# GpSimd takes the last group's roots and one scatter without a target ahead of its loop of result scatters

**Profiler page.** The page is one execution under the profiler, slowest core; times in us unless marked ns, Lnnn a source line. Parts: engine busy times, 40 slices in busy tenths (PEclk is TensorE's granted clock), DMA queues, the critical chain, the costliest instruction groups (busy, mean ns, idle before and its releaser), DMA issues.

```text
span 846.9 us, 15748 instructions
## 1 busy us (share of the span) xinstructions
PE 791.4 (93%) x4542; PEld 654.9 (77%) x4542; DVE 729.4 (86%) x2311; ACT 520.2 (61%) x1028; POOL 484.3 (57%) x496
## 2 busy tenths in 40 slices
PE   6999999999999999999999999999999899999291
PEld 4777787787887788788788788788988789999130
DVE  5889989999989998998998998988897578887398
ACT  4776776685686686677668577565544344455064
POOL 3565528536634833842753563364777777777464
PEclk9999999999999999999999999999999899999697
DMA  9325101300300210220130000031323443331483
GB/s 314 133 75 175 50 1 39 112 1 27 124 1 17 83 53 7 75 70 1 36 116 1 26 27 0 14 96 55 96 80 90 129 115 101 89 101 57 157 300 139
DMA packets 55810, 67.40 MB, mean 80 GB/s; under 512 B 9259, under 2 KB 36625, under 8 KB 55600
## 3 DMA queue, kind: packets, MB, share of 16 engines
q1 hardware_dynamic: 46160, 48.70, 18.4%
q0 software_dynamic: 8704, 16.93, 5.6%
q10 hardware_dynamic: 864, 0.76, 0.3%
HBM read 44.12 MB, written 23.28 MB: 80 GB/s over the span
## 4 chain that ended last, share of the span: by engine, by line
PE 76%; DVE 9%; POOL 5%; issue 3%; DMA 3%; SPq 2%; ACT 1%; POOLq 0%; ACTq 0%; DVEq 0%
PE bank L586 11%; PE bank L588 10%; PE bank L587 10%; PE bank L601 8%; PE bank L604 8%; PE bank L621 4%; PE bank L809 3%; PE bank L678 2%; PE bank L663 2%; PE bank L679 2%; PE bank L773 2%; POOL result L562 2%; PE bank L642 2%; DVE stat L1308 1%; PE bank L758 1%
## 5 line engine op out<-in xcount | busy, mean ns | idle before, releaser
L465 POOL TENSOR_TENSOR halves<-h,halves 128x512 fp32r<-128x512 f32 x80 | 103.7, 1296 | 193.7 <-ACT halves L836 192.8
L480 POOL DMA_INDIRECT dispatched<-payload,slots x128 | 131.0, 1024 | 34.2 <-issue 33.0
L899 ACT ACTIVATE r_sb<-bank,bias_rz 128x512 f32<-128x512 f32 x80 | 54.8, 686 | 110.3 <-PE bank L588 110.3
L957 ACT ACTIVATE adj_raw<-bank 128x512 f32<-128x512 f32 x72 | 43.0, 597 | 100.3 <-PE bank L760 100.3
L586 PE MATMUL bank<-halves,w_hh_hi 128*128 128x512 f32 x240 | 95.4, 397 | 2.6 <-DVE w_fused_lo L1219 1.3
L836 ACT ACTIVATE halves<-bank 128x256 fp32r<-128x256 f32 (+1 forms) x188 | 93.1, 515 | 7.7 <-PE bank L737 7.0
L588 PE MATMUL bank<-halves,w_hh_hi 128*128 128x512 f32 x240 | 95.0, 396 | 0.0
L587 PE MATMUL bank<-halves,w_hh_lo 128*128 128x512 f32 x240 | 94.8, 395 | 0.0
L458 POOL TENSOR_TENSOR norm<-norm,exponent 128x4 f32<-128x4 f32 x48 | 63.1, 1314 | 47.7 <-DVE norm L1006 24.5
L601 PE MATMUL bank<-edges_all,halves 128*128 128x512 f32 x320 | 90.0, 403 | 0.0
L915 ACT ACTIVATE n_sb<-t_sb,cols 128x256 f32<-128x256 f32 x160 | 72.6, 501 | 24.1 <-DVE t_sb L1196 23.6
(11 more groups left out here) (215 smaller groups left out, 2278.1 us busy)
## 6 DMA issues: line engine op xcount, KB each, us to landing
adj_raw<-in_adj SPq DMA_DIRECT2D x16, 1024.0 KB, 5.2
adj_raw<-dispatched SPq DMA_DIRECT2D x120, 65.0 KB, 1.9
payload<-in_L_ffn_w SPq DMA_DIRECT2D x8, 512.0 KB, 4.0
edges_all<-result SPq DMA_DIRECT2D x16, 256.0 KB, 3.5
x<-in_x SPq DMA_DIRECT2D x1, 3072.0 KB, 13.1
dispatched<-payload,slots POOLq DMA_INDIRECT x128, 2.4
adj_raw<-result SPq DMA_DIRECT2D x8, 256.0 KB, 5.0
payload<-result SPq DMA_DIRECT2D x8, 256.0 KB, 5.1
```

The lines of the kernel that those rows point to most:

```text
L465: pool.tensor_tensor(h_lo[s], h[s][:, :], h_hi[s].bitcast(FP32), ALU.subtract).then_inc(h_lo_ready, 1)
L480: pool.indirect_dma_start(out=dispatched[:, :], out_offset=bass.IndirectOffsetOnAxis(ap=slots[s][:, n:n + 1], axis=0), in_=payload[s][:, n ...
```

**Old kernel.**

| what | value |
|---|---|
| time, median of 3 (lowest to highest) | 850.77 us (849.45 to 851.13) |
| the profiled execution's own time | 848.69 us |
| its span in the profile | 846.9 us |
| busy: TensorE / VectorE / GpSimd | 93% / 86% / 57% of the span |
| loop of pairs, by GpSimd's scatters of results | 580.0 to 792.4 us |
| GpSimd's scatters in all | 128 of tokens, 144 of results |

**Task.**

```python
x = x + _L0_gnn_ref(_layernorm(x), adj, ...)     # per layer: agg = A^T (h W); h = GRU(agg, h)
x = x + _L0_ffn_ref(_layernorm(x), gate_w, ...)

def _L0_ffn_ref(x, ...):
    topk_vals, topk_idx = jax.lax.top_k(x @ gate_w + gate_b, 2)
    topk_w = jax.nn.softmax(topk_vals)
    h = jax.nn.relu(einsum(x, w1) + b1); expert_out = einsum(h, w2) + b2
    y = x + sum(topk_w * expert_out[topk_idx])
    return (y - mean(y)) / sqrt(var(y) + EPS) * gamma + beta
```

**Modification.** GpSimd makes both roots of the last group ahead of its loop over the pairs instead of after the scatters of pairs 1 and 3. Between the two roots it runs one scatter of the 128 padding rows, whose indices are all out of bounds, and it waits for that scatter's semaphore only after the loop. VectorE makes the statistics and moments of the last group's first sequence at the end of the recurrence's last step, and those of its second sequence in unit 1 of the loop, instead of in units 2 to 5.

```diff
+        LAST_STATS = (9, "b")
-        LAST_VECTOR = {2: ["stats 0"], 3: ["moments 0"], 4: ["stats 1"], 5: ["moments 1"],
+        LAST_VECTOR = {1: ["stats 1", "moments 1"],
...
-        LAST_RSTD = {1: 0, 3: 1}
+        REHEARSED = 16
...
-                if p in LAST_RSTD:
-                    rstd2_of(G - 1, LAST_RSTD[p])
                 if p in LAST_SEND:
                     send_rows(G - 1, *LAST_SEND[p])
 
+            rstd2_of(G - 1, 0)
+            pool.wait_ge(consts_set, CONSTS)
+            pool.indirect_dma_start(
+                out=result[:, :], out_offset=bass.IndirectOffsetOnAxis(ap=pad[:, D + 1:D + 2].bitcast(U32), axis=0),
+                in_=pad[:, 0:D], in_offset=None, bounds_check=K * T - 1, oob_is_err=False).then_inc(rehearsed, 16)
+            rstd2_of(G - 1, 1)
             pairs(pool, send_results)
+            pool.wait_ge(rehearsed, REHEARSED)
...
+                if last and (k, at) == LAST_STATS:
+                    post_stats(G - 1, 0)
+                    post_moments(G - 1, 0)
```

More of the change, by code:

```diff
@@ L227, in build @@
         hid_t_done, hid_hi_ready, hid_lo_ready, down_done, res_part, res_ready = (sem(n) for n in ("hid_t_done", "hid_hi_ready", "hid_lo_ready", "down_done", "res_part", "res_ready"))
+        rehearsed = sem("rehearsed")
         res_sent = [sem(f"res_sent{u}") for u in range(SLOTS)]
```

**After the run.** Run time stayed within half a per cent, up by 0.33%.

The changed kernel took 853.50 us (median of 8, 851.53 to 854.37), the kernel before 850.94 us on the same chip (median of 8): a ratio of 1.0033 with a 95% interval of 1.0021 to 1.0046. It is slower, by about 2.6 us in the medians. The profiled execution took 853.53 us, with a span of 851.8 us. The one profiled of the kernel before, 848.69 us, lies 2.2 us under the median beside it, so the two spans differ by more than the medians do.

A forecast was written before the change was run, and what follows sets the result against it. GpSimd looked like the limit from first scatter to last, but not all along; VectorE's result near 612.5 us was taken to set the end. -0.8 + 0.4, about -0.4 us, gave 850.4 us, range 848.0 to 852.2.

The forecast's parts named there:

- GpSimd's 4.9 us: GpSimd's scatter stream: about 4.9 us taken out, not expected to reach the end, since GpSimd waits for VectorE near 613 us.
- The 2.08 us without work behind GpSimd's first scatter: Unexplained gap behind GpSimd's first scatter: taken out of the scatter stream, 1.8 us (2.08 less the usual 0.30).
- 0.8 us are gained: ScalarE's 0.77 us wait for the first root before the payload goes; TensorE and VectorE move up at most as much.
- 0.4 us are lost to the statistics at the loop's start: Statistics and moments moved to the very first units: 0.4 us of delay at the low part of pair 1's hidden values.
- The way to the slower side: Statistics blocks, nearly 3 us, delay TensorE's first down-projections, carried through pair 11 at 613 us: about 852.2 us; slower 0.16.

The follow-up runs named there:

- the empty scatter alone: The kernel before, with only the scatter of padding rows added ahead of GpSimd's loop; 852.07 us, ratio 1.0016 (0.9999 to 1.0033).

**Why the prediction was wrong.**

The main cause of the measured 2.6 us is where VectorE's statistics went. Those of the last group's first sequence stand at the end of the recurrence's last step now, ahead of a small subtraction for which TensorE waits before it can transpose the next rows. TensorE stood idle for 1.45 us, its granted clock fell from 1.00 to 0.50, and it worked at half speed for 6 us. With VectorE's part of the change alone the kernel took 853.23 us, and 850.33 before on the same chip; with the whole change, but the statistics of each sequence placed a unit later (a unit is one round of the loop over the pairs), it took 850.52 us there.

The delay is best seen at pair 11's first scatter, where GpSimd waits for VectorE's result. On the profiles' own clocks it stands at 616.39 us, and at 613.32 before. Counted from the last transposes that TensorE makes ahead of the stretch in question, it is 3.14 us late. The steps of the prediction, each told in short in italics:

- *GpSimd's 4.9 us don't reach the end, because it waits for VectorE at pair 11.* Right, and for the reason given. In the changed kernel GpSimd waited 1.95, 1.03 and 1.11 us for VectorE before pairs 8, 9 and 11. With VectorE's part alone, where GpSimd still had the roots in its loop, it waited 0.83 us at pair 11 and came there no later: 3.10 us behind the kernel before, and 3.14 with the whole change.
- *The 2.08 us without work behind GpSimd's first scatter are taken out.* Only by name. With the empty scatter alone, 3.05 us of idle time stood ahead of the first scatter, and the second came 4.64 us after the end of the first result, where it was 3.96 before. In the changed kernel the first result ended at 581.72 us and its scatter started at 585.06, 3.34 us later; before it was 0.9 us. It didn't matter in the changed kernel, since GpSimd caught up.
- *0.8 us are gained, because ScalarE no longer waits for a root.* The wait went, as forecast, but little of it shows at pair 11. With the statistics a unit later and all of GpSimd's part kept, the payload started 0.66 us earlier than before and pair 11 came 0.28 us earlier (both counted from those transposes); the time's ratio was 0.9997 with an interval of 0.9985 to 1.0009. That run has the statistics in units 1 and 2, so the 0.28 us holds their cost there too.
- *0.4 us are lost to the statistics at the loop's start.* This is the step that failed: the term measured about 3.1 us at pair 11 (3.10 with VectorE's part alone) and 2 to 3 us in time. It was wrong in two ways. First, I looked for the harm at the hidden low part of pair 1, which had 1.48 us of idle time ahead of it. The instruction that mattered stood earlier: the low part of pair 2's rows, directly behind the statistics, whose bank TensorE needed for pair 3. It had hardly any slack: before, it ended at 572.87 us, and TensorE's transposes began at 573.02. The statistics moved its start by 1.39 us, and TensorE's idle time before the transposes became 1.45 us. Second, I priced the wait at its length and left out the clock. When TensorE was made to repeat transposes during the wait, so that the clock stayed at 1.00, pair 11 came 0.70 us later than before; without them, 3.14 us later. So 2.44 us of the delay at pair 11 belong to the clock and 0.70 to the wait. In time the difference is less sharp: with the repeated transposes the kernel took 851.83 us, a ratio of 1.0014 (1.0000 to 1.0028), which leaves about half the loss.
- *The way to the slower side: two blocks of statistics, nearly 3 us in a row, hold up TensorE's first down-projections, for 852.2 us.* The right place to look, but the two blocks didn't run in a row, and the first alone did the harm: it ran from 572.38 to 573.93 us and held up the transposes of pair 3's rows. The second started at 576.14 us, and VectorE was idle for 1.16 us behind it. This rival too lacked the clock, and the measured 853.50 us lies above it.

The trace of the kernel before held half of the clue, in its view by stretches. TensorE is busy for only 0.81, 0.65 and 0.49 us of the three microseconds from 571 to 574, with the clock still at 1.00: it was pausing there already. And from 656 to 659 us it did nothing, and the granted clock, the third number from the end of a row, was 0.50 from 659 to 665 us:

```profile
656.00:659.00 3.00, 0.00 (x0) 0.00 (x0) 0.69 (x1) 0.34 (x1) 2.32 (x3) 0.96 0.39 115
659.00:665.00 6.00, 5.33 (x26) 5.17 (x27) 1.55 (x5) 1.03 (x3) 4.48 (x5) 0.50 0.43 123
```

So it could be read beforehand that this kernel loses the clock in a pause. That pause was 4.02 us long, though; that 1.45 us would be enough could not be read there.

The Trainium skill says in "TensorE: Matmul & The Clock Gate", Part 1, that the clock has two states, half and full, and that recent activity sets which; the trace agrees, with 0.50 from 574.40 to 580.60 us and 1.00 or close to it around. The same page of the Trainium skill, under "HAM oscillation", describes a TensorE that waits for its operands and starts the next work at the lower clock. There it waits 3 to 5 us for a transfer; here 1.45 us of waiting for VectorE, behind a wait of 0.55 us, had the same effect.

The two profiled spans differ by 4.9 us, nearly twice the medians. In the profile after, a second stretch at half clock falls between 684 and 690 us, behind the wait for the last group's rows; the profile of before has 1.00 there. It needn't be an effect of the change: the kernel with the statistics a unit later has it too, and takes the time of before. The same stretch in the view by stretches, first after, then that kernel:

```profile
684.00:690.00 6.00, 3.94 (x21) 3.75 (x22) 2.24 (x6) 0.76 (x2) 4.71 (x5) 0.72 0.49 135
```

```profile
684.00:690.00 6.00, 6.00 (x42) 5.83 (x41) 3.56 (x11) 1.54 (x4) 4.69 (x5) 0.72 0.52 137
```

The length of the pause doesn't settle it. After the change TensorE waited 2.37 us for rows there and lost the clock; in the kernel that repeats transposes it waited 2.73 us, and the clock stayed at 1.00:

```profile
684.20 0.44 PE L744 MATMUL bank<-ident,adj_raw 128*128 128x128 f32 x2 [2.73 <-DMA adj_raw<-dispatched]
```

```profile
684.00:690.00 6.00, 5.80 (x52) 5.59 (x52) 3.64 (x12) 2.26 (x6) 4.48 (x6) 1.00 0.51 132
```

**What to carry to other kernels.**

Before work is moved into a "quiet" place of an engine's program, look at the very next instruction on that engine and at who waits for it, not at the next idle time. Where TensorE is already pausing, price one more wait by the clock as well as by its length: here 1.45 us of idle time cost 3.1 us at the next place that mattered, the scatter for which GpSimd waits for VectorE. And taking work off an engine gains nothing at the end if that engine then waits for another one further on, as GpSimd did here at pair 11.

**What the runs showed of the hardware that I had not expected.**

- Making four small transposes three times over, eight of them without any use, kept TensorE's clock at 1.00 while it waited for VectorE, and gave back 2.44 us of a 3.14 us delay at pair 11.
- The clock fell to 0.50 after one idle time of 1.45 us (behind another of 0.55 us) at 573 us, and in another kernel of this case it stayed at 1.00 after one of 2.73 us at 684 us. So the length of a pause alone doesn't tell whether the clock falls.
- GpSimd's first result scatter is followed by 2.08 us without work. A scatter of the same kind, run at 571.36 us with every index out of bounds, didn't take that away: the idle time came ahead of the first scatter instead (3.05 us of "issue"). The same was seen with the empty scatter at 575.97 and at 578.82 us (3.34 and 3.08 us ahead of the first scatter). What GpSimd does in it no view shows, and it stays open.
